# Moving one state's product from GpSimd to VectorE, a bias made ahead of the loop, and a new order of the stages

### Which function is being tuned?

```python
x = x + selective_scan_block(layernorm(x))   # below
x = x + experts(layernorm(x))                # e1
x = x + gated_recurrence(layernorm(x))
x = x + experts(layernorm(x))                # e2

def selective_scan_block(x):                 # x is the normed input
    ...
    # for each state n of 16, along the 512 tokens:
    h_n = exp(delta * A_n) * h_n + (delta * u) * B_n      # the scan
    y  += h_n * C_n                                       # "the product" of state n
    ...
    z = ...
    return (z - mu) * rsqrt(var + 1e-5) * ff_ln_w + ff_ln_b

def experts(x):
    ...                                      # the index of the best expert of each head
    dot = sum(x * w_down[index])
    return sum(gelu(dot) * relu(score) * w_up[index])
```

### What does the change do?

Three things are changed. State 13 leaves the list of states that GpSimd multiplies, so that VectorE multiplies it out of PSUM, and ScalarE copies no C row for it. The sums x + `ln_b` of all 16 batches are made in iteration 0: each x is loaded into a quarter of a buffer that is not in use yet (the expert rows of e2), GpSimd adds, and the sum is stored to a new tensor in DRAM, `x_shifted`; later `x_res` is loaded from there, and GpSimd's addition in each batch is gone. Nearly every entry of SLOTS and LAST_SLOTS is new; the diff shows a few of them.

```diff
@@ SLOTS: where in the order of work each stage stands (a part) @@
+SHIFT_SLOTS, SHIFT_LAG = TURN // NB, 3
...
-    "act_rstd_x": (PRE, (3,)),
-    "act_rms_x": (PRE, (6,)),
+    "act_rstd_x": (PRE, (3,)),
+    "act_rms_x": (PRE, (8,)),
...
-    "dve_stats_x": (PRE, (0,)),
-    "dve_square_x": (PRE, (5,)),
+    "dve_stats_x": (PRE, (3,)),
+    "dve_square_x": (PRE, (4,)),
...
-    "dve_dot_e1": (POST, (53, 61, 76, 77)),
+    "dve_dot_e1": (POST, (53, 62, 74, 80)),
...
-    "dve_dot_e2": (POST, (212, 220, 228, 236)),
+    "dve_dot_e2": (POST, (216, 221, 228, 236)),
...
-    "sp_xres": (POST, (4,)),
-    "sp_store": (POST, (218,)),
+    "sp_xres": (POST, (39,)),
+    "sp_store": (POST, (255,)),
...
 LAST_SLOTS = {
-    "dve_dot_e2": (POST, (211, 231, 238, 242)),
+    "dve_dot_e2": (POST, (219, 229, 238, 240)),
...
 }
 
 
-POOL_STATES = (1, 3, 5, 7, 9, 11, 13)
+POOL_STATES = (1, 3, 5, 7, 9, 11)
 FIRST_BATCHES = 0
 FIRST_POOL_STATES = tuple(range(14))
 
@@ -500,6 +501,8 @@
         a_rstd = sem("a_rstd")
         a_scaled = sem("a_scaled")
         a_shift = sem("a_shift")
+        all_in = [sem(f"all_in{m}") for m in range(NB)]
+        shifted_out = sem("shifted_out")
         x1_done = sem("x1_done")
         b_stats = sem("b_stats")
         b_logged = sem("b_logged")
@@ -540,6 +543,11 @@
         powers_i = e1.rows[:, 3, 0, 0:P // KEYS].bitcast(I32)
         powers_f = e1.rows[:, 3, 0, 0:P // KEYS]
 
+        def all_x(m):
+
+            tile, pair = divmod(m, NT)
+            return e2.rows[:, tile, 2 * pair:2 * pair + 2, :].rearrange("p h (a d) -> p (h a) d", d=P)
+
         def everywhere(row):
 
             return row.partition_broadcast(P)
@@ -656,11 +664,22 @@
                     if later(n):
                         sp.dma_start(x_in[:], A["x"][n]).then_inc(x_loaded, 16)
                 for slot in range(TURN):
+                    if isinstance(i, int) and i == 0 and slot % SHIFT_SLOTS == 0:
+                        m = slot // SHIFT_SLOTS
+                        if m >= SHIFT_LAG:
+                            sp.wait_ge(a_shift, m - SHIFT_LAG + 1)
+                            sp.dma_start(A["x_shifted"][m - SHIFT_LAG], all_x(m - SHIFT_LAG)).then_inc(shifted_out, 16)
+                        sp.dma_start(all_x(m), A["x"][m]).then_inc(all_in[m], 16)
                     for m, r, _ in due("sp_xres", i, q, slot):
                         if later(m):
                             sp.wait_ge(x1_done, at(m - 1, 1))
+                        else:
+                            for k in range(NB - SHIFT_LAG, NB):
+                                sp.wait_ge(a_shift, k + 1)
+                                sp.dma_start(A["x_shifted"][k], all_x(k)).then_inc(shifted_out, 16)
+                            sp.wait_ge(shifted_out, 16 * NB)
                         sp.dma_start(x_res[:].rearrange("p (a d) -> p a d", a=NT),
-                                     A["x"][m]).then_inc(xres_loaded, 16)
+                                     A["x_shifted"][m]).then_inc(xres_loaded, 16)
                     for m, r, _ in due("sp_store", i, q, slot):
                         sp.wait_ge(e2.added, at(m, 2, 1))
                         sp.dma_start(A["y"][m], x3[r][:]).then_inc(stored, 16)
@@ -1425,7 +1444,7 @@
                     for m, r, _ in due("dve_x1", i, q, slot):
                         dve.wait_ge(a_rstd, at(m, 1))
                         dve.wait_ge(a_scaled, at(m, 1))
-                        dve.wait_ge(a_shift, at(m, 1))
+                        dve.wait_ge(xres_loaded, (m + 1) * 16)
                         if second(m):
                             dve.wait_ge(e1.added, at(m - 2, 2, 1))
                         residual(x1[r], 1, rsA, x_res[:].rearrange("p (t d) -> p t d", t=NT), x1_done)
@@ -1489,6 +1508,8 @@
             def fetch(e, n, part):
 
                 t, first = divmod(part * GROUP, HEADS)
+                if e is e2 and not later(n) and part == 0:
+                    pool.wait_ge(shifted_out, 16 * NB)
                 if t % HALF == 0 and first == 0:
                     pool.wait_ge(e.indexed, at(n, 2, t // HALF))
                     if later(n):
@@ -1513,10 +1534,12 @@
                         pool.tensor_tensor(state, state,
                                            c_row[:].unsqueeze(1).to_broadcast([P, NH, T]),
                                            ALU.mult).then_inc(pool_read, 1)
-                    for m, r, _ in due("pool_x1", i, q, slot):
-                        rows = x_res[:].rearrange("p (t d) -> p t d", t=NT)
-                        pool.wait_ge(xres_loaded, (m + 1) * 16)
-                        pool.tensor_tensor(rows, rows, ln_b[:].unsqueeze(1).to_broadcast([P, NT, P]),
+                    if isinstance(i, int) and i == 0 and slot % SHIFT_SLOTS == 2:
+                        m = slot // SHIFT_SLOTS
+                        if m == 0:
+                            pool.wait_ge(weights_in, 16 * LOADS)
+                        pool.wait_ge(all_in[m], 16)
+                        pool.tensor_tensor(all_x(m), all_x(m), ln_b[:].unsqueeze(1).to_broadcast([P, NT, P]),
                                            ALU.add).then_inc(a_shift, 1)
                     for m, r, _ in due("pool_x3", i, q, slot):
                         pool.wait_ge(e1.added, at(m, 2, 1))
@@ -1594,5 +1617,6 @@
     tensors["x"] = tensors["x"].rearrange("b (t p) d -> b p t d", p=P)
     y = nc.dram_tensor("y", (NB, T, P), F32, kind="ExternalOutput").ap()
     tensors["y"] = y.rearrange("b (t p) d -> b p t d", p=P)
+    tensors["x_shifted"] = nc.dram_tensor("x_shifted", (NB, P, NT, P), F32, kind="Internal").ap()
     build(nc, tensors)
     return run_bass_kernel_spmd(nc, [{"in_" + k: v for k, v in data.items()}], core_ids=[0]).results[0]["y"]
```

More of the change, by code:

```diff
@@ L59 @@
     "pe_turn_x": (PRE, (11,)),
[L60 to L68, removed]
-    "pe_turn_e1": (POST, (27,)),
[L70 to L84, removed]
-    "act_rstd_x": (PRE, (3,)),
-    "act_rms_x": (PRE, (6,)),
-    "act_keep_x": (PRE, (59,)),
-    "act_norm_x": (PRE, (6,)),
@@ L89 @@
[L89 to L97, removed]
-    "act_gelu": (POST, (2,)),
[L99 to L103, removed]
@@ L104 @@
-    "act_gelu_e1": (POST, (66, 80)),
[L105 to L111, removed]
+    "pe_conv": (PRE, (15, 19, 25, 26)),
+    "pe_xproj": (PRE, (32,)),
+    "pe_rest": (PRE, (35, 36)),
+    "pe_dt": (PRE, (41, 43)),
+    "pe_skip": (CORE, (58,)),
+    "pe_out": (POST, (1,)),
+    "pe_ff1": (POST, (2,)),
@@ new lines @@
+    "pe_ff2": (POST, (6,)),
+    "pe_ln_a": (POST, (10,)),
+    "pe_turn_e1": (POST, (27,)),
+    "pe_sim_e1": (POST, (29, 38, 44, 46)),
+    "pe_flip_e1": (POST, (41, 48)),
+    "pe_code_e1": (POST, (43, 50)),
+    "pe_sum_e1": (POST, (89, 97)),
+    "pe_turn_b": (POST, (117,)),
+    "pe_xp": (POST, (118,)),
+    "pe_gate": (POST, (121,)),
+    "pe_y": (POST, (124,)),
+    "pe_z": (POST, (140,)),
+    "pe_ln_c": (POST, (146,)),
+    "pe_turn_e2": (POST, (175,)),
+    "pe_sim_e2": (POST, (177, 179, 183, 183)),
@@ new lines @@
+    "pe_flip_e2": (POST, (181, 191)),
+    "pe_code_e2": (POST, (182, 194)),
+    "pe_sum_e2": (POST, (237, 250)),
+    "act_rstd_x": (PRE, (3,)),
+    "act_rms_x": (PRE, (8,)),
+    "act_keep_x": (PRE, (60,)),
+    "act_norm_x": (PRE, (9,)),
+    "act_turn_x": (PRE, (12,)),
+    "act_conv": (PRE, (14, 21, 26, 28)),
+    "act_silu": (PRE, (25, 60)),
+    "act_dbl": (PRE, (31,)),
+    "act_soft": (PRE, (39, 42)),
+    "act_split": (PRE, (33, 36)),
+    "act_exp": (PRE, (57,)),
+    "act_ln": (PRE, (59,)),
@@ new lines @@
+    "act_out": (POST, (1,)),
+    "act_gelu": (POST, (2,)),
+    "act_rstd_a": (POST, (8,)),
+    "act_rstd_e1": (POST, (36,)),
+    "act_norm_e1": (POST, (48,)),
+    "act_turn_e1": (POST, (27,)),
+    "act_flip_e1": (POST, (40, 51)),
+    "act_gelu_e1": (POST, (66, 80)),
+    "act_scale_e1": (POST, (76, 77, 90, 92)),
+    "act_out_e1": (POST, (90, 98)),
+    "act_rstd_b": (POST, (107,)),
+    "act_norm_b": (POST, (118,)),
+    "act_turn_b": (POST, (122,)),
+    "act_xp": (POST, (122,)),
+    "act_gate": (POST, (125,)),
@@ L112 @@
     "act_tanh": (POST, (128,)),
     "act_rstd_c": (POST, (142,)),
[L114 to L120, removed]
-    "dve_stats_x": (PRE, (0,)),
-    "dve_square_x": (PRE, (5,)),
+    "act_rstd_e2": (POST, (165,)),
+    "act_norm_e2": (POST, (189,)),
+    "act_turn_e2": (POST, (177,)),
@@ L123 @@
+    "act_flip_e2": (POST, (185, 192)),
+    "act_gelu_e2": (POST, (222, 237)),
+    "act_scale_e2": (POST, (224, 234, 243, 243)),
+    "act_out_e2": (POST, (240, 253)),
+    "dve_stats_x": (PRE, (3,)),
+    "dve_square_x": (PRE, (4,)),
     "dve_shift_x": (PRE, (8,)),
     "dve_x1": (POST, (11,)),
[L125 to L128, removed]
-    "dve_dot_e1": (POST, (53, 61, 76, 77)),
@@ L130 @@
-    "dve_weigh_e1": (POST, (65, 85)),
-    "dve_stats_b": (POST, (101,)),
-    "dve_shift_b": (POST, (106,)),
-    "dve_scan_b": (POST, (126,)),
[L134 to L138, removed]
```

(95 more changed lines are left out.)

### What did one profiled run look like?

The page is one execution under the profiler, slowest core; times in us unless marked ns, Lnnn a source line. Parts: engine busy times, 40 slices in busy tenths (PEclk is TensorE's granted clock), DMA queues, the critical chain, the costliest instruction groups (busy, mean ns, idle before and its releaser), DMA issues. The chain is left out here.

```text
span 2056.1 us, 25054 instructions
## 1 busy us (share of the span) xinstructions
PE 1637.8 (80%) x6098; PEld 919.1 (45%) x6188; DVE 1709.1 (83%) x4269; ACT 1507.1 (73%) x3248; POOL 1360.1 (66%) x1209
## 2 busy tenths in 40 slices
PE   5778686979888888879798888889797987566554
PEld 2333343535454545545454545455454544343433
DVE  2889898999899999999999989899899999644331
ACT  4565585869889797979788887879787886455553
POOL 0223627287777777777778777777778788576674
PEclk8889898999999999999999999899999999797776
DMA  2000202032323223232323232232223232233332
GB/s 57 0 11 16 77 11 82 3 90 82 88 77 90 79 69 94 77 89 76 96 71 96 77 86 78 67 93 77 84 82 94 72 90 83 60 107 88 92 100 80
DMA packets 79902, 151.06 MB, mean 73 GB/s; under 512 B 20584, under 2 KB 46592, under 8 KB 79680
## 3 DMA queue, kind: packets, MB, share of 16 engines
q0 software_dynamic: 49152, 134.28, 22.9%
q1 hardware_dynamic: 29344, 14.65, 2.6%
q10 hardware_dynamic: 1248, 0.34, 0.1%
HBM read 145.01 MB, written 4.19 MB: 73 GB/s over the span
## 5 line engine op out<-in xcount | busy, mean ns | idle before, releaser
L1498 POOL DMA_INDIRECT rows<-in_experts,index x1024 | 982.7, 960 | 373.9 <-issue 286.3
L1386 DVE TENSOR_TENSOR_SCAN hp<-dA,fed_ps 128x1024 f32<-128x1024 f32 x256 | 582.9, 2277 | 6.7 <-issue 5.1
L812 PE MATMUL ysum<-hp,ident 128*128 128x512 f32 x1024 | 499.2, 633 | 11.8 <-DVE hp L1396 11.8
L1513 POOL TENSOR_TENSOR hp<-hp,c_row 128x1024 f32<-128x1024 f32 x112 | 264.3, 2360 | 294.9 <-ACT c_row L1071 194.4
L1370 DVE TENSOR_TENSOR fed_ps<-du,b_ps 128x1024 f32<-128x1024 f32 x256 | 312.7, 1222 | 53.7 <-PE b_ps L786 46.0
L1056 ACT ACTIVATE dA<-delta,decay 128x511 f32<-128x511 f32 x512 | 334.4, 710 | 23.1 <-issue 18.5
L812 PEld LDWEIGHTS ysum<-hp,ident 128*128 128x128 f32 x1024 | 211.9, 207 | 241.9 <-issue 208.4
L1035 ACT ACTIVATE rows<-rows,coef 128x128 f32<-128x128 f32 x1024 | 310.9, 390 | 7.6 <-DVE coef L1305 7.4
L1298 DVE CUSTOM_DVE_ANT_0 rows<-rows,xn 128x128 f32<-128x128 f32 x1024 | 259.9, 316 | 37.0 <-DMA rows<-in_experts,index 37.0
L743 PE MATMUL bank<-rows,ident 128*128 128x256 f32 x1024 | 251.4, 402 | 23.3 <-ACT rows L1035 23.3
L962 ACT ACT_TABLE_LOAD x190 | 243.8, 1283 | 8.3 <-PEq L570 5.0
(11 more groups left out here) (186 smaller groups left out, 2307.0 us busy)
## 6 DMA issues: line engine op xcount, KB each, us to landing
rows<-in_experts,index POOLq DMA_INDIRECT x1024, 2.8
x_in<-in_x SPq DMA_DIRECT2D x16, 256.0 KB, 4.3
x_res<-in_x SPq DMA_DIRECT2D x16, 256.0 KB, 4.5
y<-x SPq DMA_DIRECT2D x16, 256.0 KB, 2.8
rows<-in_taps SPq DMA_DIRECT2D x1, 512.0 KB
rows<-in_wq_t SPq DMA_DIRECT2D x1, 512.0 KB, 5.4
rows<-in_in_proj_t ACTq DMA_DIRECT2D x1, 256.0 KB
rows<-in_key_t SPq DMA_DIRECT2D x1, 128.0 KB, 5.4
```

The costliest lines, as they stand in the source:

```text
L812: mm = nc.tensor.matmul(ysum[:, j, :], ident[:], hp[:, BUFFER[k], j, :], start=(k == order[0]), stop=(k == order[-1]))
L1386: nc.vector.tensor_tensor_scan(flat, dA[:, n % NDA, :, :].rearrange("p a b -> p (a b)"), fed_ps[:].rearrange("p a b -> p (a b)"), 0.0, ALU ...
L1498: pool.indirect_dma_start(e.rows[:, t, h, :], None, A["experts"], bass.IndirectOffsetOnAxis(ap=e.index[:, t, h:h + 1], axis=0)).then_inc(e ...
L1513: pool.tensor_tensor(state, state, c_row[:].unsqueeze(1).to_broadcast([P, NH, T]), ALU.mult).then_inc(pool_read, 1)
```

### How long did it take before?

| | us |
|---|---|
| time, median of 3 (lowest to highest) | 2051.09 (2045.41 to 2053.64) |
| profiled execution | 2057.8 |
| its span | 2056.1 |
| VectorE busy | 1709.1 (83%) |
| TensorE matmul busy | 1637.8 (80%) |
| ScalarE busy | 1507.1 (73%) |
| GpSimd busy | 1360.1 (66%) |

### What happened to the run time?

Change in run time: +1.8%.

The changed kernel took 2085.96 us (median of 10, 2073.13 to 2107.0), the kernel before 2050.01 us (median of 10, 2043.68 to 2060.07): a ratio of 1.0176, 95% interval [1.0139, 1.0214]. It is slower, and its times are spread over 34 us where those of before are spread over 16 us. The profiled execution of the changed kernel has a span of 2089.8 us, 33.7 us more than the one of before.

The account below looks back on a forecast made before the run. The prediction took VectorE to set the pace in the steady stretch; +19 us for the added product, -28 and -8 us for shorter holds gave -17 us, so 2033 us, range 1995 to 2066.

Parts of the forecast that it names:

- The step that failed: Steady stretch: VectorE, busy 186.77 of 200 us, sets the pace; work given to it moves the end nearly one for one.
- the sum: Whole kernel: +19 us for the product, -28 us for the small operation, -8 us for dot products, giving -17 us.
- The small operation behind the scan: 128x4 operation placed directly behind the scan of state 1: saves 1.9 us a batch, about 28 us over 15.
- The dot products held less: VectorE's dot products: fewer and shorter GpSimd holds save perhaps 0.5 us a batch, 8 us.
- The added product: State 13's product on VectorE: 1.212 us a batch, 19.4 us if all of it lands on the path.
- GpSimd's addition, taken out of the iterations: Each batch on GpSimd: 1.27 us of addition removed; worth little alone, as GpSimd isn't the limit.
- The end, put at zero: The end without scans, set by chains through all engines: zero change, with 15 us either way.
- The strongest way to the other side: Small operations stay behind GpSimd or VectorE waits for later statistics; product costs 19 us: 2070 us; slower had chance 0.20.

Follow-up runs that it names:

- with seven states: The changed kernel with state 13 back on GpSimd, which then multiplies seven states; early sums and new order kept: 2095.51 us, ratio 1.0208 to the kernel before.

### Why was the prediction wrong?

**The main cause.** In the new order TensorE comes late for VectorE, partly because its clock falls to 1.2 GHz and partly by the order alone. The loss lies in the 13 steady iterations, from the third batch's last step of its scans to the last batch's: 59.1 us, in which VectorE is "busy" 14.8 us longer and idle 44.3 us longer. Two items follow the clock. `coef`, the weights of the expert rows, comes late and falls behind GpSimd's products: 29.3 us instead of 10.1. `bits`, a step on the way to the experts' index, waits for TensorE 42.6 us instead of 17.8. In three iterations that follow one another, with the same operations, of 108.9 us at the full clock, 116.0 at a mean of 0.93 and 126.3 at 0.88, `coef` took 0.7, 2.8 and 2.8 us, and `bits` waited 1.0, 3.4 and 5.6 us. One item doesn't follow the clock: the products' wait for the C row, 29.2 us instead of 0.2, is 2.0 us in each of the three.

What the clock costs was tested. With some 40 matmuls an iteration added ahead of TensorE's waits, and nothing else changed, the time fell from 2085.96 to 2030.26 us, below the 2050 us of the kernel before, at a granted clock of 0.99 instead of 0.92 in the 13 steady iterations. `coef` was back at 9.6 us, while `bits` still waited 34.1 us and the products 31.3 us for the C row. As many matmuls made the kernel before slower (2089.36 us), so they don't speed up any order. They also shift the queues, and how much of the 56 us comes from that alone wasn't separated. Nor is all of it loss that the change had brought: the dot products fell from 201.7 to 179.7 us, and they had taken 203.2 us before the change.

The Trainium skill, "TensorE: Matmul & The Clock Gate", section "HAM oscillation — how this bites in real kernels", describes a kernel whose TensorE is throttled again in each wait for a transfer and starts each piece of work cold. The trace agrees in kind, with waits for VectorE in place of transfers: after an idle time of 4.46 us a sum that takes 3.62 us at the full clock took 5.89 us. The first fall in the iteration of 116.0 us is of another kind: none of TensorE's gaps in the 10 us ahead of it was over 0.70 us.

**The step that failed** is the first: that VectorE sets the pace, and that the end moves by what its own queue gains or loses, with TensorE's times as in the rows of before. VectorE's share was read rightly (186.77 of 200 us), but neither its busy time nor its waits are its own: the sum left its waits as they were, and they grew by 44.3 us. In two iterations of the changed kernel with the same operations it was "busy" for 102.79 and for 110.66 us, and 7.4 of these 7.9 us are dot products (5.3) and weights (2.1) held behind GpSimd's products. The clock stood in the row that the prediction quoted, as 0.95, and wasn't asked what it would do.

Point by point:
- *The small operation behind the scan, 1.9 us a batch.* Right: on 128x4 elements it took 2130 ns before and 140 ns after, 2.0 us. Over the 13 iterations this gave back 20.7 us, but the same kind of hold came back at the weights of the expert rows, on 128x16 elements, for which the sum had no term: 19.2 us more.
- *The dot products held less, 0.5 us a batch.* Right in some iterations only: the 64 of an iteration took 15.5 us in an iteration of before, 14.2 us in the changed kernel at clocks of 1.00 and 0.93, but 19.5 us in the iteration at 0.88. Over the 13 iterations they took 201.7 us instead of 203.2, so next to nothing was saved.
- *The added product, 1.21 us a batch.* Its own duration is right (ten products of 1.21 us an iteration, 12.1 us, instead of nine, 10.9 us). That its price can't exceed its duration was wrong: put alone into the old order, the move made the kernel 1.9% slower, 39 us, twice the 19.4 us.
- *Not in the sum:* VectorE's last product of each batch now waits 2.0 us for its C row. The new order puts the skip matmuls (1.88 us) ahead of it in TensorE's queue, behind which a sum over expert rows stood already, and issues the product directly behind the scan, where eight dot products stood between them before.
- *The early sums and the first iterations.* Up to the third batch's last step of its scans the changed kernel won 24.8 us, which the prediction left out. The three kernels with the new order needed 314.6 us (the change), 327.3 us (with seven states) and 325.6 us (the order alone) instead of 339.4. But that GpSimd's addition, taken out of the iterations, is worth little was wrong to the other side: in the new order with seven states, taking it out made the 13 steady iterations 25.6 us longer at the same mean clock of 0.93, with the dot products taking 31.7 us more.
- *The end, put at zero.* Right: 242.2 us before, 241.6 us after. The prediction gave no reason why so many moved stages should come to nothing, so this is luck.
- *The strongest way to the other side* named 2070 us by small operations left behind GpSimd or a wait for late statistics. The side was right, the way only in part: the operation that ended behind GpSimd was another one, and where the iterations were followed it got there because TensorE was late.

**What stays open.** The parts don't add up: the new order alone costs 17 us (2069.96, ratio 1.0083), the moved product alone 39 us, the order with the early sums 43 us (2095.51, ratio 1.0208), all three together 36 us. How the 36 us divide between TensorE's fallen clock and the order's own waits and holds isn't shown. Why the moved product costs so much in the old order isn't shown, nor is whether the old order suffers from the early sums: the four times of that kernel lay between 2054.8 and 2116.72 us.

### What carries over to other kernels?

Where several engines are busy for two thirds of the time or more in lockstep, an order of work is as good as the state that it keeps the engines in: cut the trace at an event of each iteration and compare iterations of the same kernel, for if they differ in length at different granted clocks, the clock is part of the cost, and a few harmless matmuls ahead of TensorE's longest waits tell about what it costs, though not by themselves what the change has to do with it, since they shift the queues as well. Read VectorE's "busy" time with suspicion wherever GpSimd runs tensor operations: the same operation at 0.18 and at 2.31 us is a wait. And price a moved operation by what stands behind it in each queue, not by its duration alone.

### What did the runs show of the hardware?

- The VectorE operations seen to be held while a GpSimd tensor operation ran have both inputs in SBUF: `coef` 2.31 us instead of 0.18, a dot product 3.00 us where the group's mean is 0.28 at the full clock. Scans and products with an input in PSUM were not: their means stayed at 2.28 and 1.21 us. The Trainium skill, "GPSIMD Engine Reference", section "8. Key points", says that GpSimd shares its SBUF interfaces with VectorE and contends with VectorE instructions that have two SBUF inputs; the trace agrees, and the size was the surprise: the whole of GpSimd's 2.35 us.
- TensorE's clock fell in some iterations and not in others at the same place. In the stretch of 4 us ahead of the first fall of the 116.0 us iteration TensorE was busy for 2.29 us; in the same stretch of the 108.9 us iteration, where the clock stayed up, for 2.27 us. The order of work doesn't fix the outcome, which fits the 34 us by which the changed kernel's times differ.
